# More steps of the attention loop on TensorE inside the loop, fewer written out before and behind it

### What does this kernel compute?

```python
def layer0(x):                       # (2, 64, 64, 128)
    g = group_norm(x)
    q, k, v = split(g @ w_qkv + b_qkv)          # 4 heads of 32
    # each pixel attends to the 7x7 pixels around it
    attn = einsum('bhwnd,bhpwqnd->bnhwpq', q * SCALE, k_nb) + bias
    attn = softmax(attn over the 49 keys)
    out = einsum('bnhwpq,bhpwqnd->bhwnd', attn, v_nb)
    return x + out @ w_proj + b_proj
t = layer0(x) as tokens
t = t + linear_attention(layer_norm(t))         # cumulative sums over tokens
t = t + rnn(batch_norm(layer_norm(t) @ W.T))    # sigmoid recurrence
```

### What was edited?

TensorE's loop covers steps 2 to 31. Steps 2 and 3 so project two strips that aren't there, from `o_t`, which VectorE clears first; VectorE's waits for projections count from 2 (IDLE). Step 31 so scores a strip 32 that isn't there, from the queries and keys of whatever lies in the buffers; GpSimd counts its placing without placing it, and VectorE waits for these scores and reads none of them. Written out are steps -1 to 1 and 32 to 35.

```diff
                 projected = sem("projected")
+                o_cleared = sem("o_cleared")
+
+                IDLE = 2
...
                             if n + 2 < STRIPS:
                                 place_queries(n + 2)
+                            if n + 2 == STRIPS:
+
+                                pool.sem_inc(k_placed, 1)
+                                pool.sem_inc(q_placed, 1)
...
-                        for n in range(-1, 4):
+                        for n in range(-1, 2):
                             if n >= 1:
                                 turn_rest(n, n % 2)
                             score(n, n % 2)
                             if n >= 1:
                                 weigh(n, n % 2)
-                            if n >= 2:
-                                turn_output(n, n % 2)
                             if n >= 0:
                                 turn_main(n, n % 2)
-                        with pe.Fori(2, STRIPS // 2 - 1) as r:
+
+                        pe.wait_ge(o_cleared, 1)
+                        with pe.Fori(1, STRIPS // 2) as r:
                             for s in range(2):
                                 n = r * 2 + s
                                 turn_rest(n, s)
...
-                        for n in range(STRIPS - 2, STRIPS + 4):
+                        for n in range(STRIPS, STRIPS + 4):
                             if n < STRIPS + 1:
                                 turn_rest(n, n % 2)
-                            project(n, n % 2, n < STRIPS)
-                            if n < STRIPS - 1:
-                                score(n, n % 2)
+                            project(n, n % 2, False)
                             if n < STRIPS + 1:
                                 weigh(n, n % 2)
                             if n < STRIPS + 2:
                                 turn_output(n, n % 2)
-                            if n < STRIPS:
-                                turn_main(n, n % 2)
...
                             dve.wait_ge(bias_added, m + 1)
-                            dve.wait_ge(projected, m + 1)
+                            dve.wait_ge(projected, IDLE + m + 1)
...
+                        nc.vector.memset(o_t[:], 0.0).then_inc(o_cleared, 1)
                         dve.sem_inc(main_out_v, 2)
                         dve.sem_inc(normalised, 3)
                         for n in range(STRIPS + 5):
-                            if n < STRIPS:
+
+                            if n <= STRIPS:
                                 dve.wait_ge(scored, n + 1)
```

### What did one profiled run look like?

One profiled execution on the slowest core, in us unless ns is written; L12 is line 12 of the kernel. 1 busy time (PEld: TensorE's weight loads), 2 busy tenths in 40 slices (PEclk: granted clock), 3 DMA queues, 4 the chain that ended last, 5 costly groups with the idle time before them and its releaser, 6 DMA issues. The chain is left out here.

```text
span 440.8 us, 17345 instructions
## 1 busy us (share of the span) xinstructions
PE 394.8 (90%) x6743; PEld 322.9 (73%) x6743; DVE 287.0 (65%) x1298; ACT 285.8 (65%) x693; POOL 167.9 (38%) x274
## 2 busy tenths in 40 slices
PE   4899996799999999997668999999999559889996
PEld 2666665588888888886536978887878544389996
DVE  1743225489999999996645677767777758701334
ACT  2646556578888888886356767676766127567664
POOL 9593804345554554552002524252524036300000
PEclk9999998899999999998959999999999859989999
DMA  8976557557566575664000010101010154000324
GB/s 224 259 192 176 183 184 189 148 120 165 123 155 154 124 167 130 147 152 115 14 1 2 25 48 24 48 24 50 24 48 25 49 198 207 0 0 1 143 96 144
DMA packets 81094, 47.13 MB, mean 107 GB/s; under 512 B 22096, under 2 KB 76816, under 8 KB 80800
## 3 DMA queue, kind: packets, MB, share of 16 engines
q1 hardware_dynamic: 77952, 45.44, 37.2%
q0 software_dynamic: 1408, 0.71, 1.0%
q10 hardware_dynamic: 1696, 0.53, 0.6%
HBM read 29.34 MB, written 17.08 MB: 105 GB/s over the span
## 5 line engine op out<-in xcount | busy, mean ns | idle before, releaser
L876 ACT ACTIVATE probs<-probs,negmax 128x140 f32<-128x140 f32 x256 | 84.1, 400 | 24.9 <-DVE negmax L815 24.9
L815 DVE CUSTOM_DVE_ANT_0 probs<-ps_s,bias_tab 128x140 f32<-128x140 f32 x256 | 59.6, 298 | 5.2 <-PE ps_s L747 5.2
L1005 POOL TENSOR_SCALAR expo<-expo 128x512 f32<-128x512 f32 x15 | 22.3, 1487 | 75.6 <-ACT relu L1117 75.6
L643 POOL COPY probs_rest<-probs 128x80 f32<-128x80 f32 x64 | 16.2, 253 | 70.8 <-ACT probs L876 70.2
L747 PE MATMUL ps_s<-k_now,q_now 32*32 32x140 f32 x2048 | 37.0, 295 | 3.6 <-issue 2.1
L1503 DVE TENSOR_TENSOR res<-ps_a,chunked 128x256 f32<-128x256 f32 x32 | 13.6, 425 | 37.4 <-PE ps_a L1390 37.4
L770 PE MATMUL ps_o<-v_main,main_t 124*32 124x33 f32 x2048 | 31.6, 196 | 5.3 <-issue 5.3
L1384 PE MATMUL ps_r<-z_t,wn_t 128*128 (+1 forms) x176 | 35.3, 283 | 0.9 <-ACT wn_t L1449 0.9
L718 PE MATMUL ps_key<-ident,probs 128*124 128x128 f32 x256 | 35.5, 285 | 0.0
L770 PEld LDWEIGHTS ps_o<-v_main,main_t 124*32 124x32 f32 x2048 | 31.3, 111 | 5.5 <-issue 5.5
L823 DVE COPY main_t<-ps_key 124x512 f32<-124x512 f32 x32 | 22.1, 691 | 17.7 <-PE ps_key L718 16.1
(11 more groups left out here) (175 smaller groups left out, 1076.8 us busy)
## 6 DMA issues: line engine op xcount, KB each, us to landing
v_main<-v_windows SPq DMA_DIRECT2D x32, 528.0 KB
v_windows<-v_tok SPq DMA_DIRECT2D x32, 132.0 KB
res<-in_x SPq DMA_DIRECT2D x16, 256.0 KB, 5.4
t_map<-res SPq DMA_DIRECT2D x16, 256.0 KB, 2.3
chunked<-t_map SPq DMA_DIRECT2D x2, 2048.0 KB, 9.7
out<-res SPq DMA_DIRECT2D x7, 512.0 KB, 2.7
v_windows<-v_tok SPq DMA_DIRECT2D x32, 99.0 KB
v_rest<-v_windows SPq DMA_DIRECT2D x128, 16.5 KB
```

The lines of the kernel that those rows point to most:

```text
L815: nc.vector.tensor_tensor_reduce(out=probs[:, n % 2, g, h, :], in0=ps_s[h][:, g * KEYS:(g + 1) * KEYS], in1=bias_tab[:, rows, g, h, :], sc ...
L876: last = nc.scalar.activation(probs[:, n % 2, g, h, :], probs[:, n % 2, g, h, :], ACT.Exp, bias=negmax[:, n % 2, g, h:h + 1], scale=-1.0)
L1005: nc.gpsimd.tensor_scalar(expo[:, s, 0, :], expo[:, s, 0, :], 1.0, None, ALU.min)\
```

### How long did it take before?

| | |
|---|---|
| time, median of 3 | 440.76 us (439.94 to 441.25) |
| the profiled execution's own time | 443.08 us |
| its span | 440.8 us |
| PE busy | 394.8 us (90%), 6743 matmuls |
| DVE busy | 287.0 us (65%) |
| ACT busy | 285.8 us (65%) |
| granted TensorE clock, mean share | 0.955 |

### What was expected?

TensorE was taken to bound the stage, its matmuls busy for 104.45 of 106.60 us in the loop. The sum was 440.76 + 2.1 - 3.15 = 439.7 us, with 8 chances in 10 for 436.0 to 442.8 us.

### Faster or slower?

Run time went down by 0.61%.

The changed kernel takes 438.0 us (median of 6, 436.36 to 438.92) against 440.56 us, a ratio of 0.9939 (95% interval 0.9921 to 0.9957). The prediction was 439.7 us. The profiled execution of the kernel before (443.08 us) stood 2.5 us above its median, so single traces show more than the medians do.

The account below looks back on a forecast made before the run.

Parts of the forecast that it names:

- less code stands behind the loop: Step 30, behind the loop's exit: with less code there than ran before this gap came, the 2.17 us gap was expected gone.
- The added scores: One extra strip of scores ahead of step 31's weighing: 1.12 us less about 0.2 us TensorE has to spare, counted 0.9 us.
- The added projections: Two extra projections on TensorE in the loop's steps 2 and 3, 0.61 us each, expected to show nearly in full.
- the front's gap: TensorE's 3.09 us standstill near step 2's end: expected to stay; four chances in ten it goes or shrinks, worth 3.1 us and more.
- the idle time put down to nothing: Gaps no wait explains, 3.09 us in step 2 and 2.17 us in step 30, read as waits for code not there yet.
- clearing `o_t`: VectorE's clearing ahead of the loop: falls in time in which VectorE waits for the first scores; no time was added for it.
- The added work: Two projections and one strip of scores on TensorE: 2.1 us more at the end.
- The gap with what follows it: Step 30's gap and the slower matmuls after it: 2.17 + 0.53 + 0.45 = 3.15 us, expected to be saved.
- slower matmuls: After step 30's gap: eight transposes in 1.57 us against 1.04, a projection in 1.06 against 0.61, costing 0.53 + 0.45 us.

### Why was the prediction nearly right in its time and wrong in its reason?

**The main cause.** The kernel before had a gap of 2.17 us in step 30, just behind the loop, in which TensorE waited for its own instructions; the changed kernel hasn't. From the scores of step 29 to the next stage's first matmul TensorE needs 26.95 us before (26.57 in a second profile) and 23.55 us after. Of these 3.4 us, 2.17 are the gap. Some 0.5 are the clock behind it, but in that one execution only: from the gap's end to step 31's values its granted share was 0.62, eight transposes took 1.57 us, and the stretch took 3.59. In the second profile of the same kernel the share is 1.00 there (2.4 GHz), the transposes take 1.04 us as in the changed kernel, and the stretch 3.05; the gap is 2.37 us and the end still 3.0 us longer than in the changed kernel. The rest, some 0.7 us, is spread over the steps behind. The medians differ by 2.56 us, less than the end of the stage in the profiled executions.

**Why the gap goes: not as predicted.** The prediction said that it goes because less code stands behind the loop. That step failed: with steps 30 and 31 written out behind the loop again, and all other work that of the changed kernel, the time was 437.8 us and the end 23.66 us. That the gap went as forecast was luck: the change happened to move the code. What counts is where in TensorE's pages of 256 instructions (16 KB) a stretch lies. A page comes as one packet of the instruction queue. Its packet starts only after the page ahead of it is entered, and behind every such gap over 1 us its first instruction ran 2.3 to 2.7 us after the packet's start. In step 30 of the kernel before, the scores began, and with them the page, at 201.27 us, the packet at 203.26, and TensorE went on at 205.82. There the loop ended 28 instructions short of a page's end, and the page entered then held just the scores and nearly all values of step 30, which run in 2.4 us. In the changed kernel the pages end at other places, and the two steps that the loop now covers are run from pages that it has loaded. Shifting the code shows that it is the place: with 64 increments of an unused semaphore put ahead of TensorE's code in the kernel before, step 30 ran without the gap (end 24.21 us), with 34 too (23.52 us), and 122 in the version with steps 30 and 31 written out brought 2.17 us back at the same 12 matmuls (end 27.71 instead of 23.66 us).

The Trainium skill, "Runtime: NRT & Kernel Launch", section "Instruction fetch mechanics", says that instructions come in blocks of 16 KiB, 256 instructions, fetched while the current block runs, and that the cost of crossing is "mostly hidden". The packets of 16 KB agree; here crossings that weren't hidden took 2.17 and 3.09 us. By the same section a branch to a place outside the current window of two pages stalls on a fetch; here a loop of 654 instructions, over two and a half pages, ran from 99 to 203 us without one, which agrees with the 128 KiB (2048 instructions) that the section gives for TensorE.

**What the shift alone is worth in time.** Less than the gap. With the shift of 34, which delays nothing, the kernel before took 440.3 us against 441.24. In its trace crossings at the front show gaps of 5.80 us in all in return, against 3.09 and 3.93 in the two profiles of the kernel before; that this is so in its faster executions isn't shown. Either half of the change alone gave all of its gain: with only the loop's end moved, so that it covers steps 4 to 31, the time was 438.05 us, with only its start moved, 2 to 29, it was 437.87 (440.61 for the kernel before beside them). The first takes the dense scores and values of step 30 into the loop, the second moves them by 634 instructions against the pages' ends; the same gap can be gained once only.

**The added scores cost next to nothing.** The prediction counted 0.9 us for scoring the strip that isn't there, 1.12 less the 0.21 us that TensorE waited ahead of step 31's values:

```profile
209.41 0.67 PE L764 MATMUL ps_o<-v_rest,rest_t 80*32 80x132 f32 x8 [0.21 <-DVE o_n L833]
```

This was the step with the wrong price: that wait was short because TensorE came late, at a granted clock of 0.62. In the second profile of the same kernel, with the gap but at the full clock, it waits 0.82 us there, and with the gap gone and no extra scores 1.20 us, for ScalarE. In two kernels that differ by the extra scores alone, both with steps 30 and 31 written out and without the gap, TensorE took 5.45 us with them from step 30's scores to step 31's values (200.02 to 205.47) and 5.38 without (200.49 to 205.87); the times were 437.8 and 437.87 us. The median spans, from the first to the last instruction, were 436.0 and 435.6 us, so up to 0.4 us of cost may be hidden by what lies outside the span (see the last section).

**The added projections don't show either.** 1.2 us were counted. The first stands ahead of the front's gap, where TensorE has to wait for the page anyway. From step 0's scores to those of step 8 the changed kernel takes 37.52 us, and two more versions with the same front 38.10 and 38.35; without the projections it is 38.13 and 38.07 us in the two profiles of the kernel before and 37.68 with only the loop's end moved. That is no difference clear of the scatter. The gap itself scatters too: 2.35, 3.22 and 2.40 us with the projections, 3.09 and 2.94 in the kernel before.

**What held.** The front's gap stays, since the same number of new instructions comes before it; the idle time put down to nothing was indeed a wait for code, as the instruction queue's packet 2.4 to 2.6 us ahead of its end and the shifts show; and clearing `o_t` fell into idle time (VectorE did it at 66.11 us and went on waiting for the first scores until 67.64). The added work was counted at 2.1 us and shows no cost clear of the scatter. The gap with what follows it was counted at 3.15 us; the end of the stage shows 3.0 to 3.4, of which the 0.98 us counted for slower matmuls were about 0.5 in one profile and nothing in the other. With the added terms at zero and the end at 3.4 us the sum would give 437.4 us from the earlier median of 440.76, against 438.0 measured; the prediction of 439.7 us was 1.7 us too high.

**What stays open.** The time from a page's entry to the start of the next one's packet isn't fixed. Counted by instructions, it was 2.0 us in step 30 of the kernel before, but 1.1 us in the version with steps 30 and 31 written out, which enters a page 1.2 us after the start of the same scores, and up to 4.5 us elsewhere; in the loop's first pass the kernel before runs into the next page 3.6 us after entering one, without a gap. The value loads may have a part in it: in step 30 they kept the DMA engines busy until the moment at which the packet started (a share of 1.04 from 201.75 to 203.25 us and 0.20 in the 0.75 us behind that). How much of the 4.5 us is due to them wasn't tried. Nor is it shown why the median gain is smaller than that of the single traces; the work behind the attention stage scatters by over 1 us between profiles, 216.7 and 215.3 us in the two of the kernel before, 216.8 in that of the changed one.

### What carries over to other kernels?

Code that is written out is not free when it is dense: here pages came 4.4 us apart on average at the front, while in the loop 256 instructions take 3.3 us (8.44 us for 654), those of step 30's scores and values 2.4, and a loop whose pages are loaded fetches nothing. When an idle time is put down to "issue", look for a packet of the instruction queue just ahead of it, and count instructions to the next such gap; then know that any edit ahead of it, even of a few idle instructions, moves it, so an unrelated change can gain or lose some us this way. Don't price added work by a slack read where the engine came late at a low clock: it was 0.21 us there, and 0.82 in the next profile of the same kernel.

### What did the runs show of the hardware that was not expected?

- An increment of a semaphore on TensorE cost some 0.15 us: with 62 of them ahead of it the first matmul ran at 10.42 us and with 64 at 10.72, and 60 ahead of step 0's scores made 9.08 us of 2.14 (9.08 / 60 = 0.15).
- In that kernel, shifted by 122 instructions, steps 0 to 8 took 34.02 us instead of 38.10 unshifted, though its granted clock was lower there (0.93 against 0.96): TensorE's matmuls stood idle for 0.74 us instead of 5.12, and the gaps of 3.22 and 1.11 us are not there. One page came in the long wait ahead (at 70.8 us) and the next only behind it (81.6 us), so this long wait didn't bring several. So some 4 us of the front, too, depend on where the pages end; no run here gains them without the delay.
- The time exceeds the profiled span by 2.2 to 2.3 us in every kernel without the extra scores, and by 1.8 us in every kernel with them. So about 0.45 of the 2.56 us lie outside the span; no run here shows why.
